# Softmax attention: outputs turned by block transposes on VectorE, scaled on GpSimd, output product accumulated over head groups

**Profiler page.** How to read it: one execution, slowest core, us unless ns; L and a number is a source line. 1 busy time by engine, 2 the same in 40 slices (tenths; PEclk the granted TensorE clock), 3 DMA queues, 4 the chain that set the end, 5 groups by cost and what they waited for, 6 DMA issues and landing times. The chain is left out here.

```text
span 1021.2 us, 17621 instructions
## 1 busy us (share of the span) xinstructions
PE 776.1 (76%) x6743; PEld 349.3 (34%) x6744; DVE 691.9 (68%) x1302; ACT 511.7 (50%) x970; POOL 224.5 (22%) x271
## 2 busy tenths in 40 slices
PE   4747987774642799993588899999999999727880
PEld 2314224652531466662321122222222222414560
DVE  5647996545867444344869899999999991473345
ACT  2563552125521233331243788888888888413342
POOL 0001000000402466651565020010000000016650
PEclk9978999987865699997675999999999999957995
DMA  3080000000016011113286603203110000051112
GB/s 103 2 163 3 2 1 3 5 3 0 1 32 267 27 43 43 42 37 95 94 226 137 185 2 74 62 14 75 39 37 2 3 3 2 5 228 40 42 37 85
DMA packets 40049, 57.81 MB, mean 57 GB/s; under 512 B 12000, under 2 KB 27296, under 8 KB 39200
## 3 DMA queue, kind: packets, MB, share of 16 engines
q1 hardware_dynamic: 36000, 48.56, 17.7%
q0 software_dynamic: 3968, 8.13, 3.0%
HBM read 37.74 MB, written 14.75 MB: 51 GB/s over the span
## 5 line engine op out<-in xcount | busy, mean ns | idle before, releaser
L867 DVE TENSOR_REDUCE arena<-psum 128x1 f32<-128x1024 f32 x256 | 301.1, 1217 | 25.9 <-PE psum L749 23.2
L963 ACT ACTIVATE arena<-psum 128x512 f32<-128x512 f32 x512 | 267.0, 603 | 51.6 <-PE psum L763 51.6
L749 PE MATMUL psum<-arena 56*128 56x512 bf16 x512 | 180.9, 412 | 8.0 <-DVE arena L867 4.1
L763 PE MATMUL psum<-arena 59*128 59x512 bf16 x512 | 156.5, 386 | 9.8 <-ACT arena L963 6.6
L774 PE MATMUL psum<-arena 128*32 128x512 f32 x1024 | 137.0, 608 | 8.7 <-issue 8.7
L763 PEld LDWEIGHTS psum<-arena 59*128 59x128 bf16 x512 | 37.7, 94 | 170.5 <-ACT arena L963 148.1
L437 POOL DMA_INDIRECT rows_y<-arena x62 | 62.8, 1013 | 60.2 <-DVE arena L392 56.8
L352 PEld LDWEIGHTS psum<-arena 128*128 128x128 f32 x496 | 62.7, 192 | 35.6 <-issue 27.4
L352 PE MATMUL psum<-arena 128*128 (+1 forms) x496 | 66.9, 278 | 7.5 <-ACT arena L416 6.5
L343 PE MATMUL psum<-arena 128*128 x124 | 69.5, 644 | 3.7 <-DVE arena L377 2.1
L432 POOL DMA_INDIRECT arena<-rows_x,arena x62 | 61.8, 996 | 37.8 <-issue 15.5
(11 more groups left out here) (263 smaller groups left out, 1151.9 us busy)
## 6 DMA issues: line engine op xcount, KB each, us to landing
arena<-scr_k SPq DMA_DIRECT2D x15, 448.0 KB
arena<-scr_q SPq DMA_DIRECT2D x15, 448.0 KB
arena<-in_f_up SPq DMA_DIRECT2D x1, 4096.0 KB, 12.8
arena<-rows_y SPq DMA_DIRECT2D x12, 256.0 KB, 4.5
scr_q<-arena SPq DMA_DIRECT2D x8, 384.0 KB, 3.7
arena<-in_f_down SPq DMA_DIRECT2D x1, 2048.0 KB, 18.1
rows_x<-xn SPq DMA_DIRECT2D x2, 1024.0 KB, 15.8
scr_k<-arena SPq DMA_DIRECT2D x8, 256.0 KB, 6.4
```

Of the source, the lines that this page charges most:

```text
L749: mm = pe.matmul(ps[:, bank + half, :], q[rows, k, h, (qh * 4 + qt) * P:(qh * 4 + qt + 1) * P], kk[rows, k, h, half * BLK:(half + 1) * BLK ...
L763: pe.matmul(ps[:, n % 3, :], kk[0:KA, k, h, kb * P:(kb + 1) * P], q[0:KA, k, h, qh * BLK:(qh + 1) * BLK], start=True, stop=True).then_inc( ...
L867: dve.tensor_reduce(mx[:, qh, h * 4 + qt:h * 4 + qt + 1], ps[:, bank:bank + 2, :].rearrange("p a b -> p (a b)"), X, ALU.max).then_inc(S("a ...
L963: act.activation(pt[:, (u % 3) * HG + h, :], ps[:, n % 3, :], ACT.Exp, scale=float(HD) ** -0.5).then_inc(S("a1_exp"), 1)
```

**Starting point.**

| | before |
|---|---|
| time, median of 3 runs | 1024.7 us (1020.61 to 1026.19) |
| the profiled execution | time 1022.53 us, span 1021.2 us |
| TensorE busy (PE) | 776.1 us, 76% of the span |
| VectorE busy (DVE) | 691.9 us, 68% |
| ScalarE busy (ACT) | 511.7 us, 50% |
| GpSimd busy (POOL) | 224.5 us, 22% |
| 843 to 859 us of the span | PE 14.20, DVE 1.50, ACT 14.05 us busy, clock 1.00 |
| 859 to 884 us | PE 24.20, DVE 6.26, ACT 15.92 us busy, clock 1.00 |
| 884 to 896 us | PE 4.67, DVE 8.62, ACT 3.25 us busy, clock 0.89 |

**Computes.**

```python
# second attention: 2 sequences of 1024 tokens, E = 128, 16 heads of 8
q = (x @ Wq.T + bq).reshape(b, l, H, HD).transpose(0, 2, 1, 3)     # k and v alike
q = _apply_rope(q, cos, sin); k = _apply_rope(k, cos, sin)
scores = jnp.einsum('bhsd,bhed->bhse', q, k) * scale
attn = jax.nn.softmax(scores, axis=-1)
out = jnp.einsum('bhse,bhed->bhsd', attn, v)
out = out.transpose(0, 2, 1, 3).reshape(b, l, e)
return out @ Wo.T + bo
...
x = x + _L1_attn_ref(_layernorm(x, axis=-1), ...)
```

**Modification.** Each half of a group (4 heads x 32 rows, 512 queries) is turned in blocks of 32x32 by VectorE, so that head h of a block of queries stands in columns; VectorE takes the reciprocals of the 16 sums, GpSimd multiplies, and VectorE turns the blocks back, to the layout that the half had. TensorE then multiplies the half, without any turning, with a quarter of the output weights (padded to 32 rows per head), and the four groups accumulate in one PSUM bank per 512 tokens. 14 of the 16 halves' products stand in the loop, at slots 4, 5, 7, 8, 10, 11, 13, 14, 16, 17, 19, 20, 22 and 23, where slot 2i is behind the value matmuls and slot 2i + 1 behind scores 3 of the i-th unit after the last tile of the first pass. The fifteenth stands between the last two sets of value matmuls, the last one behind them; the last half is turned straight from PSUM and multiplied on VectorE. The turning by TensorE, two passes of copies on ScalarE and the separate output product are gone. The output weights are loaded as 128x512 in place of 128x128.

```diff
--- before.py
+++ after.py
@@ -668,8 +668,9 @@
 
 
 def attn1_memory(c, w):
-    for n in ("wq", "wqs", "wk", "wks", "wv", "wo"):
+    for n in ("wq", "wqs", "wk", "wks", "wv"):
         c.load("a1_" + n, w["a1_" + n], [D, D])
+    c.load("a1_wo", w["a1_wo"], [P, NG, D])
     c.load("a1_bcol", w["a1_bcol"], [D, 4])
     c.load("a1_bv", w["a1_bv"].partition_broadcast(P), [P, D])
     c.load("a1_bo", w["a1_bo"].partition_broadcast(P), [P, D])
@@ -687,7 +688,8 @@
     c.sb("a1_mn", [P, 2, HG * 4])
     c.sb("a1_ms", [P, 3, 32], BF16)
     c.sb("a1_mt", [P, 3, 32], BF16)
-    c.sb("a1_rd", [P, 2, NTB, HG])
+    c.sb("a1_ob", [P, 2, BLK])
+    c.sb("a1_rd", [P, 2, BLK // 32])
 
 
 def tile_at(n):
@@ -702,6 +704,12 @@
 def tiles_before(u):
 
     return [n for n in (2 * u + AHEAD, 2 * u + AHEAD + 1) if n < TILES]
+
+
+def out_slot(n):
+
+
+    return 4 + 3 * n // 2
 
 
 def attn1_pe(c):
@@ -775,16 +783,15 @@
                            pt[:, (u % 3) * HG + h, :], start=kb == 0, stop=kb == NTB - 1, skip_group_check=True)
         mm.then_inc(S("a1_pv"), 1)
 
-    def out_turned(n):
-        k = n % 2
-        if n >= 2:
-            pe.wait_ge(S("a1_at"), n - 1)
-        pe.wait_ge(S("a1_red"), TILES)
-        pe.wait_ge(S("a1_o"), QH * (n + 1))
-        for j in range(NTB):
-            mm = pe.transpose(ps[:, 3 + 2 * k + j // TPB, j % TPB * P:(j % TPB + 1) * P],
-                              o[:, n * QH + j // TPB, j % TPB * P:(j % TPB + 1) * P], m["ident"][:])
-        mm.then_inc(S("a1_ot"), 1)
+    def project_out(n):
+
+        g, b = n // QH % NG, n // QH // NG * QH + n % QH
+        pe.wait_ge(S("a1_back"), n + 1)
+        for j in range(TPB):
+            mm = pe.matmul(ps[:, 3 + b, j * D:(j + 1) * D], o[:, n, j * P:(j + 1) * P], m["a1_wo"][:, g, :],
+                           start=g == 0 and j == 0, stop=g == NG - 1, skip_group_check=True)
+        if g == NG - 1:
+            mm.then_inc(S("a1_out"), 1)
 
     project(0)
     project(1)
@@ -801,6 +808,8 @@
     for n in range(AHEAD):
         max_half(n, 0)
         max_half(n, 1)
+    slots = {out_slot(n): n for n in range(G * QH - 2)}
+    first = (TILES - AHEAD) // 2
     for u in range(G * U):
         beside = tiles_before(u)
         for i, n in enumerate(beside or (None, None)):
@@ -812,24 +821,12 @@
                 max_half(n, 1)
             if i == 0 and u >= 2:
                 values(u - 2)
-        if not beside and u >= G * U - G + 1:
-            out_turned(u - (G * U - G + 1))
+            if 2 * (u - first) + i in slots:
+                project_out(slots[2 * (u - first) + i])
     values(G * U - 2)
+    project_out(G * QH - 2)
     values(G * U - 1)
-    out_turned(G - 1)
-    for b in range(NB):
-        pe.wait_ge(S("a1_at"), (b // QH + 1) * NG)
-        for j in range(TPB):
-            mm = pe.transpose(ps[:, b % 3, j * P:(j + 1) * P], m["xn"][:, b * TPB + j, :], m["ident"][:])
-        mm.then_inc(S("a1_att"), 1)
-        if b == 2:
-            pe.wait_ge(S("a1_ct"), 1)
-    for b in range(NB):
-        pe.wait_ge(S("a1_ct"), b + 1)
-        for j in range(TPB):
-            mm = pe.matmul(ps[:, 3 + b, j * D:(j + 1) * D], xnT[:, (b * TPB + j) * P:(b * TPB + j + 1) * P],
-                           m["a1_wo"][:], start=True, stop=True)
-        mm.then_inc(S("a1_out"), 1)
+    project_out(G * QH - 1)
 
 
 def attn1_dve(c, x):
@@ -886,20 +883,53 @@
         if n >= 19 and (n - 19) % 16 == 0:
             max_rows((n - 19) // 16)
     max_rows(2 * G - 1)
-    for n in range(G):
-        b, g, k = n // NG, n % NG, n % 2
-        dve.wait_ge(S("a1_ot"), n + 1)
-        sums = ps[:, 3 + 2 * k:5 + 2 * k, :].rearrange("p a b -> p (a b)").rearrange("p (t h d) -> p t h d", t=NTB, d=32)
-        dve_step(c, dve.reciprocal(m["a1_rd"][:, k], sums[:, :, :, HD]))
-        dve.tensor_tensor(
-            m["xn"][:, b * NTB:(b + 1) * NTB, g * 32:(g + 1) * 32].rearrange("p t (h d) -> p t h d", d=HD),
-            sums[:, :, :, 0:HD], m["a1_rd"][:, k].unsqueeze(3).broadcast_to([P, NTB, HG, HD]),
-            ALU.mult).then_inc(S("a1_at"), 1)
-    dve.wait_ge(S("a1_biased"), 1)
-    for b in range(NB):
+    o, ob, rd = m["a1_o"], m["a1_ob"], m["a1_rd"]
+    halves = G * QH
+
+    def by_head(n):
+        return ob[:, n % 2, :].rearrange("p (t d) -> p t d", d=32)
+
+    def turn(n):
+
+        if n < halves - 1:
+            dve.wait_ge(S("a1_o"), n + 1)
+            source = o[:, n, :]
+        else:
+            dve.wait_ge(S("a1_pv"), G * U)
+            source = ps[:, 7, :]
+        if n >= 2:
+            dve.wait_ge(S("a1_back"), n - 1)
+        dve.transpose(ob[:, n % 2, :], source).then_inc(S("a1_turned"), 1)
+        dve.wait_ge(S("a1_turned"), n + 1)
+        dve.reciprocal(rd[:, n % 2, :], by_head(n)[:, :, HD]).then_inc(S("a1_rec"), 1)
+
+    def turn_back(n):
+        dve.wait_ge(S("a1_scaled"), n + 1)
+        dve.transpose(o[:, n, :], ob[:, n % 2, :]).then_inc(S("a1_back"), 1)
+
+    def add_out(b):
         dve.wait_ge(S("a1_out"), b + 1)
         xb = x[:, b * TPB:(b + 1) * TPB, :]
         own.on(dve.tensor_tensor(xb, xb, ps[:, 3 + b, :].rearrange("p (t d) -> p t d", d=D), ALU.add))
+
+    dve.wait_ge(S("a1_biased"), 1)
+    for n in range(halves - 1):
+        turn(n)
+        if n:
+            turn_back(n - 1)
+        if n == 10:
+            add_out(0)
+        if n == 11:
+            add_out(1)
+    turn_back(halves - 2)
+    turn(halves - 1)
+    dve.wait_ge(S("a1_rec"), halves)
+    last = by_head(halves - 1)[:, :, 0:HD]
+    dve.tensor_tensor(last, last, rd[:, (halves - 1) % 2, :].unsqueeze(2).broadcast_to([P, BLK // 32, HD]),
+                      ALU.mult).then_inc(S("a1_scaled"), 1)
+    turn_back(halves - 1)
+    add_out(2)
+    add_out(3)
 
 
 def attn1_act(c):
@@ -964,11 +994,6 @@
         if u > 1 and u % NTB == 1:
             act.wait_ge(S("a1_pv"), u - 1)
             act.copy(o[:, u // NTB - 1, :], ps[:, 7, :]).then_inc(S("a1_o"), 1)
-    act.wait_ge(S("a1_pv"), G * U)
-    act.copy(o[:, G * QH - 1, :], ps[:, 7, :]).then_inc(S("a1_o"), 1)
-    for b in range(NB):
-        act.wait_ge(S("a1_att"), b + 1)
-        act.copy(m["xnT"][:, b * BLK:(b + 1) * BLK], ps[:, b % 3, :]).then_inc(S("a1_ct"), 1)
 
 
 def pool_step(c, instruction):
@@ -1051,6 +1076,12 @@
         split_rows(e)
         if e >= 6 and e % 2 == 0 and e // 2 + 1 < G:
             values(e // 2 + 1)
+    for n in range(G * QH - 1):
+        k = n % 2
+        pool.wait_ge(S("a1_rec"), n + 1)
+        rows = m["a1_ob"][:, k, :].rearrange("p (t d) -> p t d", d=32)[:, :, 0:HD]
+        pool.tensor_tensor(rows, rows, m["a1_rd"][:, k, :].unsqueeze(2).broadcast_to([P, BLK // 32, HD]),
+                           ALU.mult).then_inc(S("a1_scaled"), 1)
 
 
 def attn1_sp(c):
@@ -1144,7 +1175,8 @@
         out[f"a1_w{n}"] = a[f"L1_attn_W{n}"].T
         out[f"a1_w{n}s"] = a[f"L1_attn_W{n}"][swap].T
     out["a1_wv"] = a["L1_attn_Wv"].T
-    out["a1_wo"] = a["L1_attn_Wo"].T
+    by_group = a["L1_attn_Wo"].T.reshape(NG, HG, HD, D).transpose(1, 2, 0, 3)
+    out["a1_wo"] = np.pad(by_group, ((0, 0), (0, 32 - HD), (0, 0), (0, 0))).reshape(P, NG, D)
     bq, bk = a["L1_attn_bq"], a["L1_attn_bk"]
     out["a1_bcol"] = np.stack([bq, bq[swap], bk, bk[swap]], 1)
     out["a1_bv"], out["a1_bo"] = a["L1_attn_bv"], a["L1_attn_bo"]
```

**Predicted.** The prediction took the TensorE-ScalarE chain after the last row maximum to bound the attention stage's end. Turnings removed -4.2, products added +10.9, shorter tail -4.0 gave +2.7 us: 1027.0 us, range 1020.5 to 1031.5.

**Outcome.** Slower: a run takes 0.57% more time than it did.

The kernel after takes 1030.69 us (median of 10 runs, 1027.96 to 1033.91), the kernel before beside it 1025.22 us (10 runs, 1020.61 to 1027.2): ratio 1.0057, 95% interval 1.004 to 1.0075. It is slower by 0.57%, clear of noise.

The account below looks back on a forecast made before the run.

Parts of the forecast that it names:

- What bounds the stretch: After the last row maximum: a chain between TensorE and ScalarE, 2.39 us a unit, 0.33 of it ScalarE waiting for TensorE.
- What goes: In the loop: six of seven turnings by TensorE go, 0.70 us each, 4.2 us less.
- What is added: the mis-sized term: In the loop: 14 further output products, seven behind value matmuls at 0.94 us, seven behind fourth scores at about 0.62, +10.9 us.
- The place by the last value matmuls: At the loop's end: an output product of about the same length stands in place of the seventh turning.
- VectorE does not set it: In the loop: VectorE's transposes with a reciprocal take about 1.65 us per half block, against 2.6 us of TensorE per product.
- The strongest way to the other side: In the loop: block transposes and POOL's multiply exceed 2.6 us per half block, TensorE waits, kernel near 1032 us; slower given 0.20.
- the place counts: In the loop: TensorE time between value matmuls and next scores lengthens it fully; after the fourth scores it is partly hidden.
- The tail: From the end of the last value matmuls to the end of the last add: 8.2 to 4.2 us, giving back 4.0.
- The sum: Whole kernel: -4.2 + 10.9 - 4.0 = +2.7 us, inside the spread of the runs.
- the case that was given 0.20: Whole kernel: slower by over 0.5%, chance 0.20.

**Why the prediction was right, and which term was mis-sized.**

The main cause of the outcome: the change puts 14 output products into a loop in which TensorE and ScalarE already wait for each other, and TensorE's time for them lengthens it. The loop, from the last row maximum to the last value matmuls, went from 38.06 to 47.05 us; with 12 of the 16 products left out it fell to 35.92 us and the kernel to 1018.19 us, against 1025.63 before. The shorter tail, from there to the last addition, 8.17 to 4.07 us, gives back less than half. Together 46.23 became 51.12 us, +4.9, and the medians differ by 5.5 (1025.22 to 1030.69).

- **What bounds the stretch.** The prediction read from ScalarE's 0.33 us wait per unit (one block of 128 keys for 512 queries) that TensorE's order of work sets the loop. Right: a product between values and scores lengthens a unit from 2.39 to 3.48 us, by all of its 1.09, and ScalarE's wait from 0.33 to 1.42.
- **What goes.** It took 0.70 us for each of six turnings by TensorE, 4.2 us. The trace of before has these six units at 3.08 or 3.09 us against 2.39; no run took the turnings out alone.
- **What is added: the mis-sized term.** The prediction said "3.7 / 4 = 0.94" for a product (with the row's 3.7 it is 0.93, with the trace's 3.74 it is 0.94), 0.94 us for seven and 0.62 for seven, 10.9 us. Measured: 1.09 and 0.76 to 0.77, 7 x 1.09 + 7 x 0.76 = 12.95 us. The 0.94 came from the old product, 32 matmul records in one row; a product here is eight between other work. In a row of 128 records a product takes 0.91 us, alone it holds the next scores for 1.09, and two together for 1.98: a burst costs some 0.19 us once, beyond its matmuls. The 0.62 had the same fault the other way round: it called the product shorter than the old turning, while it is 0.06 longer. The old turning held the scores for 866.99 - 865.96 = 1.03 us:

```profile
865.96 1.09 PE L785 MATMUL psum<-ident,arena 128*128 128x128 f32 x8
...
866.99 0.60 PE L763 MATMUL psum<-arena 59*128 59x512 bf16 x2
```

- **The place by the last value matmuls.** The prediction put a product there in place of the seventh turning at no difference. From the last value matmuls but two to the end of the loop it is 4.47 us before and 4.69 after, +0.22. With it 12.95 - 4.2 + 0.22 = 8.97, and the loop grew by 8.99 us. The prediction had 6.7.
- **VectorE does not set it.** It was sized at 1.65 us a half and takes 1.68. With the turning of 15 halves left out the loop is 47.03 us, as with it. The strongest way to the other side, that the transposes and GpSimd's multiply would make TensorE wait, did not happen. Its time, near 1032 us, is nearer to the measured one than the 1027.0 that was forecast, but not for its reason.
- **Where the products stand.** The forecast that the place counts was right: with all 14 behind the last scores of a unit the loop was 45.48 us in place of 47.05, and with all 16 behind the loop, where they run in one row, loop and tail together were 48.93 us in place of 51.12. These are differences of single traces. The medians fell by 4.2 and 4.7 us, to 1026.52 and 1026.0, and by 2.1 with the turning left out, where the loop stayed; why they fell by more stays open.
- **The tail.** Forecast 8.2 to 4.2 us, measured 8.17 to 4.07. In part this is luck: its product holds the last addition for 897.51 - 896.32 = 1.19 us in place of 0.94, and reciprocal and multiply take 0.25 and 0.29 us in place of at most 0.42 each.
- **The sum.** +2.7 us was forecast, +4.9 stands in the traces and +5.5 in the medians. 1030.69 us lies in the range of 1020.5 to 1031.5, near its upper end, and the width of the range covers the mis-sized term. The kernel is slower by 0.57%, the case that was given 0.20; within half a per cent had been given 0.65.

One cost neither kernel shows, since both hide it: ScalarE's copy of a finished half out of PSUM, 0.59 us, for which the next value matmuls wait. With all products behind the loop it lengthened one unit from 2.39 to 3.08 us. The loop without products is therefore 33.71 us and not 33.0, and 33.71 - 0.69 + 12.95 + 1.07 for the fifteenth product = 47.04 is the changed kernel's 47.05. The 1.07 is the 4.69 us of above less the 3.62 us of the same stretch without a product.

In the row of 128 records it is (14.56 - 0.275) / 127 = 0.1125 us from one to the next, each with a weight load of its own; a load's own record is 192 ns long, so that neighbouring loads overlap. The Trainium skill (TensorE: Matmul & The Clock Gate, LDWEIGHTS) says that a weight load takes its number of columns divided by 1.2, in nanoseconds, 107 ns for 128 columns. The trace's spacing of 112.5 ns for load and matmul together comes near it, the record of a load, 192 ns, does not. An estimate by that page, 8 x 107 = 0.86 us for a product, would be below the 0.91 measured in a row and further from the 1.09 of a lone product.

What stays open: why a lone burst costs the 0.19 us. It is near the 192 ns that one of these weight loads takes in the records, as if the first load had nothing to hide beneath; no run took it apart. About 0.6 us between the traces' 4.9 and the medians' 5.5 are not assigned; the runs spread by several us.

**What to carry to other kernels.**

Where two engines wait for each other in a loop, work put on one of them lengthens it, except for what falls into a wait of that engine (0.33 of 1.09 us behind the last scores), even if another engine is idle beside it: an idle VectorE made room for the turning, but the product was TensorE's. Price a short burst by a short burst of the same kind, by the time from its start to the start of what follows, and not by the mean of a long row: 1.09 against 0.91 us here. When the start of a stage moves by 11 us from run to run, compare stretches between two events inside the stage. Work that is taken out can also lay bare what it hid: without the products a copy of 0.59 us lengthened one unit by 0.69 us.

**What the runs showed of the hardware.**

- Four float32 matmuls of 128x128 with a stationary tile each, eight records in the trace, hold the next scores for 1.09 us; 64 in a row, 128 records, take 14.56 us, 0.91 us for four; granted clock 1.00 in these stretches.
- A block transpose of 128x512 float32 on VectorE takes 0.65 to 0.71 us from SBUF and 0.72 us from PSUM, so that turning a half from PSUM directly costs hardly more than from a copy.
- VectorE's transposes and GpSimd's multiplies (0.41 us for 128x128) ran beside ScalarE and TensorE without any effect on the loop: 47.05 us with them, 47.03 without.
